# First attention stage: the row maximum taken off by GpSimd before the transpose, one exponential per head after it, and two sets of bf16 parts

## The diff under test

GpSimd takes (-1) times the score plus `nmax` in place in `sc`, for 14 of 16 heads; ScalarE does it for heads 5 and 13. TensorE transposes these differences instead of the exponentials, and ScalarE makes one 128x512 exponential per head from PSUM into `pt`, for all heads. `prob`, the two kinds of copies and their semaphores go. ScalarE writes the hi part itself with two more reads of the projection in PSUM, so GpSimd's split has three steps instead of four; `parts` has two sets, by the batch's parity, and the count of landed transfers two semaphores. The wait for the stack's reader moves from GpSimd's last step to the queue that issues the transfers.

```diff
--- before.py
+++ after.py
@@ -259,22 +259,22 @@
     nc = c["nc"]
     scale = -1.0 / float(np.sqrt(DH))
     DEPTH = 4
+    BY_ACT = (5, 13)
     with nc.cleanup_on_exit(), ExitStack() as ctx:
         sb = lambda name, shape, dt=F32: ctx.enter_context(nc.sbuf_tensor("a_" + name, shape, dt))
         sem = lambda n: nc.alloc_semaphore("a_" + n)
         wq, wk, wv, bv = (sb(n, [P, D]) for n in ("wq", "wk", "wv", "bv"))
-        bqk, zero = sb("bqk", [P, 2]), sb("zero", [P, 2])
+        bqk = sb("bqk", [P, 2])
         bias = sb("bias", [P, NH, TPB, SEQ])
         xh = sb("xh", [P, TPB, D])
         xt = sb("xt", [P, 2, SEQ])
         qk = sb("qk", [P, 2, SEQ])
         rest = sb("rest", [P, 2, SEQ])
-        parts = sb("parts", [P, 3, 2, SEQ], BF16)
+        parts = sb("parts", [P, 2, 3, 2, SEQ], BF16)
         stack = sb("stack", [P, 2, 2, NH, SEQ], BF16)
         va = sb("va", [P, 2, TPB, NH, VW])
         sc = sb("sc", [P, DEPTH, TPB, SEQ])
         nmax = sb("nmax", [P, DEPTH, TPB])
-        prob = sb("prob", [P, DEPTH, TPB, SEQ])
         pt = sb("pt", [P, 2, GH, TPB, SEQ])
         ot = sb("ot", [P, NG, SEQ])
         rec = sb("rec", [P, TPB * NH])
@@ -284,14 +284,19 @@
         ps_qk, ps_xt, ps_v = c["psum"][:, 6], c["psum"][:, 7, 0:SEQ], c["psum"][:, 7, SEQ:2 * SEQ]
         ps_f = c["psum"][:, 6:8]
 
-        passed = sem("passed")
+        passed, passed_pool = sem("passed"), sem("passed_pool")
         weights, bias_in, preset, cleared, bias_neg, bq_ready = (
             sem(n) for n in ("weights", "bias_in", "preset", "cleared", "bias_neg", "bq_ready"))
-        xh_done, xt_ps, xt_sb, qk_ps, v_ps, qk_sb, v_sb, parts_done, stacked, pool_chain = (
-            sem(n) for n in ("xh_done", "xt_ps", "xt_sb", "qk_ps", "v_ps", "qk_sb", "v_sb", "parts_done", "stacked", "pool_chain"))
-        s_ready, m_done, e_done, t_done, ce_done, co_done, av_done, o_done, f_ps, f_done, dve_chain = (
-            sem(n) for n in ("s_ready", "m_done", "e_done", "t_done", "ce_done", "co_done", "av_done", "o_done", "f_ps", "f_done", "dve_chain"))
+        xh_done, xt_ps, xt_sb, qk_ps, v_ps, qk_sb, v_sb, rest_done, mid_done, parts_done, less_act = (
+            sem(n) for n in ("xh_done", "xt_ps", "xt_sb", "qk_ps", "v_ps", "qk_sb", "v_sb", "rest_done", "mid_done", "parts_done", "less_act"))
+        s_ready, m_done, less_done, t_done, e_done, av_done, o_done, f_ps, f_done, dve_chain = (
+            sem(n) for n in ("s_ready", "m_done", "less_done", "t_done", "e_done", "av_done", "o_done", "f_ps", "f_done", "dve_chain"))
         STACK = 16 * 2 * NTERM
+        stacked = [sem("stacked0"), sem("stacked1")]
+
+        def stack_count(n, u):
+            return (n - u) * (STACK // 2) + STACK
+
 
         issue_loads, take_moments, ident_loaded = load_steps(c, ctx, x_dram, ident_dram)
         take_roots, take_rstd = rstd_steps(c, "a_", double=False)
@@ -307,43 +312,59 @@
 
             def stack_up(n, u):
                 sp.wait_ge(parts_done, n + 1)
+                if later(n, 2):
+                    sp.wait_ge(s_ready, NH * (n - 1))
                 for t in range(NTERM):
                     for side, part in ((0, Q_PART[t]), (1, K_PART[t])):
-                        sp.dma_start(stack[t * DH:(t + 1) * DH, u, side], parts[:, part, side, :]).then_inc(stacked, 16)
+                        sp.dma_start(stack[t * DH:(t + 1) * DH, u, side], parts[:, u, part, side, :]).then_inc(stacked[u], 16)
 
             sp.wait_ge(cleared, 1)
             stack_up(0, 0)
-            sp.wait_ge(preset, 4)
+            sp.wait_ge(preset, 3)
             stack_up(1, 1)
             each_pair(sp, c["batches"], lambda n, u: stack_up(n + 2, u))
-            sp.wait_ge(stacked, STACK * (c["batches"] + 2))
+            for u in range(2):
+                sp.wait_ge(stacked[u], stack_count(c["batches"] + u, u))
 
         @block.gpsimd
         def _(pool):
             nc.gpsimd.memset(va[:, :, :, :, :], 0.0).then_inc(preset, 1)
-            nc.gpsimd.memset(zero[:, :], 0.0).then_inc(preset, 1)
             nc.gpsimd.memset(stack[:, 1], 0.0).then_inc(preset, 1)
-            pool.wait_ge(preset, 3)
+            pool.wait_ge(preset, 2)
             nc.gpsimd.memset(va[:, :, :, :, DH:DH + 1], 1.0).then_inc(preset, 1)
 
-            def split(n):
-                pool.wait_ge(qk_sb, n + 1)
-                if later(n):
-                    pool.wait_ge(stacked, STACK * n)
-                step, settle, steps = chain(pool, pool_chain, n * 2)
-                hi, mid, lo = (parts[:, k] for k in range(3))
-                step(nc.gpsimd.tensor_tensor(hi, qk[:, :, :], zero[:, :].rearrange("p (a o) -> p a o", o=1).broadcast_to([P, 2, SEQ]), ALU.add))
-                settle()
-                nc.gpsimd.tensor_tensor(rest[:, :, :], qk[:, :, :], hi, ALU.subtract)
-                step(nc.gpsimd.tensor_tensor(mid, qk[:, :, :], hi, ALU.subtract))
-                settle()
-                if later(n, 2):
-                    pool.wait_ge(s_ready, NH * (n - 1))
-                nc.gpsimd.tensor_tensor(lo, rest[:, :, :], mid, ALU.subtract).then_inc(parts_done, 1)
-
-            split(0)
-            split(1)
-            each_pair(pool, c["batches"], lambda n, u: split(n + 2))
+            def split(n, u, part):
+                hi, mid, lo = (parts[:, u, k] for k in range(3))
+                if part == 0:
+                    pool.wait_ge(qk_sb, n + 1)
+                    nc.gpsimd.tensor_tensor(rest[:, :, :], qk[:, :, :], hi, ALU.subtract).then_inc(rest_done, 1)
+                elif part == 1:
+                    nc.gpsimd.tensor_tensor(mid, qk[:, :, :], hi, ALU.subtract).then_inc(mid_done, 1)
+                else:
+                    pool.wait_ge(rest_done, n + 1)
+                    pool.wait_ge(mid_done, n + 1)
+                    nc.gpsimd.tensor_tensor(lo, rest[:, :, :], mid, ALU.subtract).then_inc(parts_done, 1)
+
+            def less_max(n, s):
+                at = s % DEPTH
+                pool.wait_ge(m_done, n * NH + s + 1)
+                pool.sem_inc(passed_pool, 1)
+                for qt in range(TPB):
+                    ins = nc.gpsimd.tensor_scalar(sc[:, at, qt, :], sc[:, at, qt, :], -1.0, nmax[:, at, qt:qt + 1],
+                                                  ALU.mult, ALU.add)
+                ins.then_inc(less_done, 1)
+
+            def batch(n, u):
+                for s in range(NH):
+                    if s not in BY_ACT:
+                        less_max(n, s)
+                    if s in (10, 11, 12):
+                        split(n + 2, u, s - 10)
+
+            for n in range(2):
+                for k in range(3):
+                    split(n, n, k)
+            each_pair(pool, c["batches"], batch)
 
         @block.scalar
         def _(act):
@@ -357,30 +378,32 @@
                     act.wait_ge(v_ps, n - 1)
                 nc.scalar.activation(xt[:, u], ps_xt, ACT.Copy).then_inc(xt_sb, 1)
 
-            def copy_qk(n):
+            def copy_qk(n, u):
                 act.wait_ge(qk_ps, n + 1)
                 if later(n):
                     act.wait_ge(parts_done, n)
+                if later(n, 2):
+                    act.wait_ge(stacked[u], stack_count(n - 2, u))
+                nc.scalar.activation(parts[:, u, 0, 0, :], ps_qk[:, 0:SEQ], ACT.Identity, bias=bqk[:, 0:1], scale=scale)
+                nc.scalar.activation(parts[:, u, 0, 1, :], ps_qk[:, SEQ:2 * SEQ], ACT.Identity, bias=bqk[:, 1:2])
                 nc.scalar.activation(qk[:, 0, :], ps_qk[:, 0:SEQ], ACT.Identity, bias=bqk[:, 0:1], scale=scale)
                 nc.scalar.activation(qk[:, 1, :], ps_qk[:, SEQ:2 * SEQ], ACT.Identity, bias=bqk[:, 1:2]).then_inc(qk_sb, 1)
 
+            def less_max(n, s):
+                at = s % DEPTH
+                act.wait_ge(m_done, n * NH + s + 1)
+                for qt in range(TPB):
+                    ins = nc.scalar.activation(sc[:, at, qt, :], sc[:, at, qt, :], ACT.Identity, bias=nmax[:, at, qt:qt + 1],
+                                               scale=-1.0)
+                ins.then_inc(less_act, 1)
+
             def exps(n, s):
-                h, at = n * NH + s, s % DEPTH
-                act.wait_ge(m_done, h + 1)
-                if s >= DEPTH or later(n):
-                    act.wait_ge(t_done, h + 1 - DEPTH)
-                for qt in range(TPB):
-                    ins = nc.scalar.activation(prob[:, at, qt, :], sc[:, at, qt, :], ACT.Exp,
-                                               bias=nmax[:, at, qt:qt + 1], scale=-1.0)
-                ins.then_inc(e_done, 1)
-
-            def copy_pt(n, s):
-                act.wait_ge(t_done, n * NH + s + 1)
-                g, j = s // GH, s % GH
-                if j == 1 and (g > 1 or later(n)):
+                h, g = n * NH + s, s // GH
+                act.wait_ge(t_done, h + 1)
+                if s % GH == 0 and (g > 1 or later(n)):
                     act.wait_ge(av_done, n * NG + g - 1)
```

(51 more changed lines are left out.)

## What the kernel has to compute

```python
def _L0_attn_a_ref(x, Wq, bq, Wk, bk, Wv, bv, rel_emb):   # 16 heads, dk = 8, L = 256
    q = heads(x @ Wq + bq)
    k = heads(x @ Wk + bk)
    v = heads(x @ Wv + bv)
    scores = jnp.einsum('bhid,bhjd->bhij', q, k) / jnp.sqrt(jnp.float32(dk))
    bias = rel_emb[:, rel_idx]
    attn = jax.nn.softmax(scores + bias[None], axis=-1)
    out = jnp.einsum('bhij,bhjd->bhid', attn, v)
    return out.transpose(0, 2, 1, 3).reshape(B, L, D)
...
x = x + _L0_attn_a_ref(_layernorm(x, axis=-1), ...)
```

## Baseline

| | before |
|---|---|
| median of 3 runs | 4517.0 us (4509.39 to 4521.51) |
| profiled execution: its own time | 4535.01 us |
| profiled execution: span | 4533.2 us |
| PE / PEld busy in the span | 4071.7 us (90%) / 2818.2 us (62%) |
| DVE / ACT / POOL busy | 3002.3 us (66%) / 2557.7 us (56%) / 1290.8 us (28%) |
| granted TensorE clock, mean | 0.97 |

### Profiler output for the unedited kernel

The page is one execution under the profiler, slowest core; times in us unless marked ns, Lnnn a source line. Parts: engine busy times, 40 slices in busy tenths (PEclk is TensorE's granted clock), DMA queues, the critical chain, the costliest instruction groups (busy, mean ns, idle before and its releaser), DMA issues. The chain is left out here.

```text
span 4533.2 us, 121903 instructions
## 1 busy us (share of the span) xinstructions
PE 4071.7 (90%) x40028; PEld 2818.2 (62%) x40028; DVE 3002.3 (66%) x10724; ACT 2557.7 (56%) x6589; POOL 1290.8 (28%) x1690
## 2 busy tenths in 40 slices
PE   4888886989998789999999998888999999999887
PEld 3666664667775566666666665445767776777543
DVE  6888886556675555555555554996665665656698
ACT  4898886312222256666666665224666666666522
POOL 2122112222232333333333333112333333333211
PEclk9999998989999899999999998998999999999999
DMA  5433443000000021111111112000000000000000
GB/s 102 37 37 35 37 37 32 0 8 0 0 0 3 9 26 23 23 23 23 23 23 23 23 23 30 1 0 20 1 1 1 1 1 1 1 1 1 11 16 19
DMA packets 137177, 76.40 MB, mean 17 GB/s; under 512 B 10896, under 2 KB 135216, under 8 KB 136368
## 3 DMA queue, kind: packets, MB, share of 16 engines
q1 hardware_dynamic: 136880, 72.44, 12.9%
HBM read 14.74 MB, written 4.19 MB: 4 GB/s over the span
## 5 line engine op out<-in xcount | busy, mean ns | idle before, releaser
L2121 PE MATMUL banks<-r_kt,r_spread 128*32 128x256 f32 x8224 | 617.0, 390 | 54.1 <-ACT r_prob L1920 24.0
L1920 ACT ACTIVATE r_prob<-banks,r_nmax 128x256 f32<-128x256 f32 x1026 | 462.1, 519 | 327.1 <-DVE r_nmax L2003 318.6
L675 POOL TENSOR_SCALAR c_prob<-c_prob,c_share 128x128 f32<-128x128 f32 (+1 forms) x1024 | 423.9, 425 | 758.0 <-DVE c_share L792 757.9
L2003 DVE TENSOR_REDUCE r_nmax<-banks 128x2 f32<-128x512 f32 x513 | 353.3, 689 | 346.3 <-PE banks L2127 333.3
L718 ACT ACTIVATE c_prob<-c_sc,c_nmax 128x128 f32<-128x128 f32 (+1 forms) x1028 | 456.2, 446 | 42.1 <-DVE c_nmax L782 40.9
L373 ACT ACTIVATE a_prob<-a_sc,a_nmax 128x256 f32<-128x256 f32 x1026 | 450.1, 504 | 49.0 <-DVE a_nmax L445 42.4
L445 DVE CUSTOM_DVE_ANT_0 a_sc<-banks,a_bias 128x256 f32<-128x256 f32 x1028 | 388.2, 418 | 110.7 <-PE banks L545 87.7
L782 DVE CUSTOM_DVE_ANT_0 c_sc<-banks,c_mask 128x128 f32<-128x128 f32 (+1 forms) x1028 | 323.6, 352 | 126.0 <-PE banks L877 67.6
L2010 DVE COPY r_pt<-banks 128x512 f32<-128x512 f32 x256 | 275.6, 1076 | 125.3 <-PE banks L2137 125.3
L2137 PE MATMUL banks<-ident,r_prob 128*128 128x128 f32 x2048 | 336.5, 287 | 0.0
L555 PE MATMUL banks<-ident,a_prob 128*128 128x128 f32 x2048 | 316.6, 278 | 16.0 <-DVE a_pt L455 6.6
(11 more groups left out here) (283 smaller groups left out, 8646.0 us busy)
## 6 DMA issues: line engine op xcount, KB each, us to landing
a_stack<-a_parts SPq DMA_DIRECT2D x408, 64.0 KB
r_stack<-r_parts SPq DMA_DIRECT2D x408, 64.0 KB
x_stream<-in_x SPq DMA_DIRECT2D x8, 512.0 KB, 7.3
a_bias<-in_a_bias SPq DMA_DIRECT2D x4, 1024.0 KB, 8.2
out<-x_stream SPq DMA_DIRECT2D x16, 256.0 KB, 2.3
g_w<-in_g_w SPq DMA_DIRECT2D x2, 512.0 KB
f_w<-in_f_w SPq DMA_DIRECT2D x4, 128.0 KB
g_w_in<-in_g_in SPq DMA_DIRECT2D x2, 256.0 KB
```

The lines of the kernel that those rows point to most:

```text
L675: ins = nc.gpsimd.tensor_scalar(prob[:, at, span], prob[:, at, span], 0.0, share[:, at, t:t + 1], ALU.add, ALU.mult)
L1920: ins = nc.scalar.activation(prob[:, s % 2, i, :], ps_s[:, s % 2, i * SEQ:(i + 1) * SEQ], ACT.Exp, bias=nmax[:, s % 2, i:i + 1], scale=-1.0)
L2003: nc.vector.tensor_reduce(nmax[:, s % 2, :], ps_s[:, s % 2].rearrange("p (i k) -> p i k", i=2), AX.X, ALU.min).then_inc(m_done, 1)
L2121: nc.tensor.matmul(ps_s[row:row + width, s % 2, i * SEQ:(i + 1) * SEQ], spread[:, u, q0 + j].rearrange("p h t -> p (h t)"), kt[:, u, :], s ...
```

## Timing with the edit

Change in run time: +1.5%.

| | before | after |
|---|---|---|
| median | 4519.26 us (4 runs, 4509.39 to 4527.76) | 4583.09 us (4 runs, 4581.58 to 4591.18) |
| ratio | | 1.0146, 95% interval 1.0125 to 1.0167: slower by 1.5% |
| profiled execution, span | 4533.2 us | 4579.8 us |
| ACT / DVE / POOL busy in the span | 2557.7 / 3002.3 / 1290.8 us | 2371.9 / 2874.2 / 1669.8 us |

The account below looks back on a forecast made before the run. The prediction took a 21.5 us loop of split and transfers, beside nearly full PE, ACT and DVE, to bound each batch; a period of 18.9 us, 3.0 us less, times 32, takes 95 us off 4517: 4425 us, range 4380 to 4490.

Parts of the forecast that it names:

- GpSimd's sum: GpSimd per batch: 28 multiply-adds at 477 ns, 13.4 us, plus three split steps of 1.16 us: 16.9 us, with waits perhaps 18.
- so transfers, GpSimd and PE end near each other, at 17 to 19 us: Per batch of the changed stage: about 16.7 us of transfers, GpSimd 16.9 to perhaps 18 us, PE 19.3 us with modelled tails.
- The loop of split and transfers: GpSimd's split waits 16.7 us for the previous batch's transfers, then takes 4.7 us: 21.5 us a batch, cut by two sets.
- The relief of ScalarE and VectorE: Per batch, ACT trades exponentials and copies for about 14 us in all; DVE loses 5.5 us of copies, to about 14 us.
- The period of 18.9 us: Time per batch of the changed stage: 3.0 us less than about 21.9 us, times 32 batches, 95 us off 4517.
- The way to the slower side: Multiply-add beside busy DVE costs 849 ns: GpSimd needs 27.3 us a batch, 5.4 us more, kernel 4690 us; slower 0.08.

## Afterwards

### Why the prediction of a faster kernel was wrong

The main cause of the slowdown is one place in GpSimd's order. The three steps that split q and k of a later batch into bf16 parts (the split) stand between GpSimd's multiply-adds of heads 10 to 13, and the first of them waits for q and k, which ScalarE copies only after head 9. Each batch GpSimd waited 2.9 us there (48.5 us in 17 batches). TensorE, which transposes the differences that GpSimd makes, ran out of them and stood for 3.0 us (51.7 us in 17 batches), and behind the stall the granted clock was at its lower level. With q and k copied two heads earlier, and nothing else moved, the kernel took 4491 us instead of 4583: 92 us, more than the whole loss of 64. With the split on VectorE it took 4482 us.

- **GpSimd's sum.** The prediction gave GpSimd 28 multiply-adds of 477 ns and three steps of 1.16 us, 16.9 us a batch. They took 480 ns, and GpSimd was busy 204.9 of 300 us, 16.3 us of a 23.8 us batch. The number was right. The step that failed is the next one, "so transfers, GpSimd and PE end near each other, at 17 to 19 us": it compared sums over a batch, as if work could move within it. GpSimd worked its queue in order: VectorE had finished head 11 at 403.7 us, but its multiply-adds stood behind the waiting step and began only at 407.1 us. What counts is the longest stretch in which GpSimd hands TensorE nothing: from 403.1 to 408.0 us here, 4.9 us, against a lead of at most three heads (about 3.8 us, an estimate from 20.2 us for 16 heads without the stall).
- **The clock.** A fall of TensorE's clock was not in the sum, which thereby put it at nothing. After the two stalls of each batch the granted clock was 0.50 for about 3 us, and the mean of the stage 0.93. With 16 useless transposes in the stall the clock stayed at 1.00 and the kernel took 4547 us, 36 us less; the traces put the slow stretch at 1.3 us a batch (a period of 22.5 us for 23.8). The Trainium skill, "TensorE: Matmul & The Clock Gate", section "HAM oscillation — how this bites in real kernels", describes the same pattern, a loop that waits in every pass and works at half clock after each wait. The trace agrees in the pattern, with 1.11 us for four transposes that take 0.60 us elsewhere; the waits were shorter here, 2.32 and 0.72 us, than in that section's kernel, where they are about 3 to 5 us.
- **The loop of split and transfers.** With one set of parts a split had to wait until the transfers of the split before had landed. This was said to hold the period at 21.5 us, and it was right: the kernel before with two sets of parts alone took 4480 us (0.9911, 0.9889 to 0.9933), 1.3 us less a batch by the two medians.
- **The relief of ScalarE and VectorE.** The work left to each was put at about 14 us a batch; it was 13.5 and 14.9 us (169.5 and 188.1 of 300 us). For ScalarE the prediction's own terms add up to 13.0 us and not to 14, which changes nothing in the forecast. The relief bought nothing that shows: with the stall out of the way the whole change took 4482 to 4491 us, and two sets of parts alone 4480.
- **The period of 18.9 us.** It was forecast below TensorE's own 19.3 us of busy time, which was taken for padded by modelled ends of matmuls. With the split on VectorE TensorE was still busy 276 of 300 us, 18.6 us of a 20.2 us batch, and short waits made the rest. So the forecast of 4425 us stood about 57 us too low even without the stall. With half of the matmuls with V left out of that kernel the period fell by 1.2 of the 1.7 us removed: TensorE's work is a large part of what holds it there, but not all, and the rest stays open.
- **The way to the slower side.** It was priced at 4690 us, for a multiply-add that takes 849 ns. The multiply-add was not slow (480 ns); the kernel became slower by order, which was not among the cases weighed.

In sum, from 4519 us: two sets of parts take off about 42 us, the rearranged attention (all the rest of the change, with the split out of GpSimd's queue) about nothing, and the split in GpSimd's queue puts about 101 us on. Of these 92 go when its wait for q and k is shortened by the earlier copy, and some 36 to 42 come through the clock (36 us by the medians, 32 times 1.3 us by the trace).

### What to carry to other kernels

Before an engine with spare time is put into the middle of a per-item chain, write down its queue in order around its other work, and compare the longest gap between two items (the waits in front of that other work too) with the lead that the buffers give; the busy sum says nothing about it. A stall of TensorE may cost more than its length: here 3.0 us cost 1.3 us more in clock, so a stall is worth filling or moving first. And a change of two parts is best timed part by part: here the small one carried the gain.

### What the runs showed of the hardware

A stall's price is not its length alone. The kernel before had one wait of TensorE for transfers in a batch. From 100 us of the span on, 21 of these waits were 0.23 to 1.97 us long, and the clock stayed at 1.00; nine were 2.10 to 3.28 us long, and after six of them the clock was at 0.50 for about 3 us, after three (2.19, 2.42 and 2.43 us) it stayed at 1.00. In the kernel after, waits of 2.32 and 0.72 us follow each other with little work between them, and the clock fell to 0.50 in all 32 batches.

GpSimd and VectorE slow each other only in some instructions. VectorE's add-and-minimum, which reads its scores from PSUM, took 418 ns before and 420 ns beside the multiply-adds, but its 128x128 subtract-and-multiply of SBUF data went from 342 to 480 ns in the mean; with the split on VectorE, whose steps read two operands from SBUF, GpSimd's multiply-add went from 480 to 525 ns in the mean (the median 482 ns, the longest 1427 ns). The Trainium skill, "SBUF — State Buffer", section "SBUF: two separate sides", says that GpSimd shares a port pair with VectorE, which contends for it in a two-port mode or with two SBUF inputs; these rows agree, though none shows the mode of an instruction.
